# Regrouped gathers, one layout of row copies and another order of layer 1 in a recommender kernel

### Which function is being tuned?

```python
e = stack([tbl_f[ids[:, f]] for f in range(39)], axis=1)      # 1024 x 39 x 16, float32
# as batches of (b, 39, 16): x0 = xk = e
for idx, (W, b) in enumerate([(w0, b0), (w1, b1), (w2, b2)]):
    z = relu(einsum('bhd,bkd,hks->bsd', x0, xk, W) + b[None, :, None])   # 128 outputs s
    if idx != 2:
        xk = z[:, :64, :]
        direct.append(z[:, 64:, :])
    else:
        direct.append(z)
logit = sum(concatenate(direct, axis=1), axis=-1)             # 1024 x 256
h = concatenate([logit, dense_ctx], axis=1)
h = relu(h @ W_top1 + b_top1); h = relu(h @ W_top2 + b_top2)
y = h @ W_top3
```

### What does the change do?

Layer 1 takes its pairs in the order D P D P D P P W W W instead of P D P D P D P W W W. GpSimd issues seven of the ten gathers behind its last low part of layer 1 (pair 6) and one each behind pairs 1, 3 and 5 of layer 2. The five layouts of the copies become one for all tiles: 32 copies of each quad, next to each other, the layout that tiles 14 to 20 had before.

```diff
+COPIES = 32
-LAYOUTS = [
-    (16, 5 * QUAD_COLS + 1024, QUAD_COLS, COLS),
-    (16, QUAD_COLS, 16 * QUAD_COLS, COLS),
-    (32, QUAD_COLS, 32 * QUAD_COLS, COLS),
-    (16, CHUNKS * (COLS + 128), QUAD * (COLS + 128), COLS + 128),
-    (32, 5 * QUAD_COLS + 128, QUAD_COLS, COLS),
-]
-GROUP = -(-TILES // len(LAYOUTS))
...
-KINDS = {1: "PDPDPDPWWW", 2: "WPDPWPDPDP"}
+KINDS = {1: "DPDPDPPWWW", 2: "WPDPWPDPDP"}
+GATHERS_BEHIND = {1: {6: 7}, 2: {1: 1, 3: 1, 5: 1}}
...
-        x0c = nc.dram_tensor("x0c", (TILES, COPY_SPACE), f32, kind="Internal").ap()
+        x0c = nc.dram_tensor("x0c", (TILES, QUADS, COPIES, QUAD * COLS), f32, kind="Internal").ap()
...
             def copy(k):
...
+                half = COPIES // 2
                 for a in range(2):
...
+                    start = rows_of(k, QUAD * a, SCRATCH_ROWS)
+                    quads = bass.AP(start.tensor, start.offset, [[0, half], [2 * QUAD * COLS, QUADS], [1, QUAD * COLS]])
+                    sp.dma_start(x0c[k, :, half * a:half * (a + 1), :].rearrange("q n c -> n q c"), quads).then_inc(s_copied[k % 4], 16)
...
             def spread(k, q):
...
+                copies = x0c[k, q, :, :].unsqueeze(1)
                 r = (QUADS * k + q) % QUAD_RING
...
+                sp.dma_start(x0_rows[:, r, :, :].rearrange("p c s -> p (c s)"),
+                             copies.broadcast_to([COPIES, 128 // COPIES, QUAD * COLS])).then_inc(s_x0[r], 16)
...
                 for la in (1, 2):
                     for j in of_kind(la, "P"):
                         subtract(k, la, j)
-                        gather(k + 4, g)
-                        g += 1
-                for g in range(g, GATHERS):
-                    gather(k + 4, g)
+                        for _ in range(GATHERS_BEHIND[la].get(j, 0)):
+                            gather(k + 4, g)
+                            g += 1
```

More of the change, by code:

```diff
@@ L28 @@
 QUAD_RING = 6
-QUAD_COLS = QUAD * COLS
-LAYOUTS = [
-    (16, 5 * QUAD_COLS + 1024, QUAD_COLS, COLS),
-    (16, QUAD_COLS, 16 * QUAD_COLS, COLS),
-    (32, QUAD_COLS, 32 * QUAD_COLS, COLS),
-    (16, CHUNKS * (COLS + 128), QUAD * (COLS + 128), COLS + 128),
-    (32, 5 * QUAD_COLS + 128, QUAD_COLS, COLS),
-]
-GROUP = -(-TILES // len(LAYOUTS))
-COPY_SPACE = 32 * (5 * QUAD_COLS + 1024)
 GATHER = 128
@@ L205, in build @@
         split_stage = {1: stage[:, 0:2 * n_split[1] * SIZE], 2: stage[:, 2 * n_split[1] * SIZE:2 * (n_split[1] + n_split[2]) * SIZE]}
-        def spread_done(at):
-            return 16 * sum(1 if LAYOUTS[n // QUADS // GROUP][3] == COLS else QUAD for n in range(at % QUAD_RING, at + 1, QUAD_RING))
         block = ctx.enter_context(nc.Block())
@@ L228, in repeat @@
                              bass.AP(once.tensor, once.offset, [[piece, 16], [0, REPEATS], [1, piece]])).then_inc(s_repeated, 16)
[L230 to L240, removed]
             def copy(k):
-                copies, pitch, quad, row = LAYOUTS[k // GROUP]
-                half = copies // 2
+                half = COPIES // 2
                 for a in range(2):
[L247 to L256, removed]
+                    start = rows_of(k, QUAD * a, SCRATCH_ROWS)
+                    quads = bass.AP(start.tensor, start.offset, [[0, half], [2 * QUAD * COLS, QUADS], [1, QUAD * COLS]])
+                    sp.dma_start(x0c[k, :, half * a:half * (a + 1), :].rearrange("q n c -> n q c"), quads).then_inc(s_copied[k % 4], 16)
             def sides(k):
@@ L277, in spread @@
                 if q == 0:
-                    sp.wait_ge(s_copied[k % 4], copied(k))
-                copies, pitch, quad, row = LAYOUTS[k // GROUP]
+                    sp.wait_ge(s_copied[k % 4], 2 * 16 * (k // 4 + 1))
+                copies = x0c[k, q, :, :].unsqueeze(1)
                 r = (QUADS * k + q) % QUAD_RING
[L281 to L287, removed]
+                sp.dma_start(x0_rows[:, r, :, :].rearrange("p c s -> p (c s)"),
+                             copies.broadcast_to([COPIES, 128 // COPIES, QUAD * COLS])).then_inc(s_x0[r], 16)
             sp.dma_start(index_sb[:, :], ids).then_inc(s_ids, 16)
@@ L518, in product @@
                 if la == 1 and j % 2 == 0:
-                    dve.wait_ge(s_x0[at % QUAD_RING], spread_done(at))
+                    dve.wait_ge(s_x0[at % QUAD_RING], 16 * (at // QUAD_RING + 1))
                 if j == 0:
```

### Where does the old version spend its time?

The page is one execution under the profiler, slowest core; times in us unless marked ns, Lnnn a source line. Parts: engine busy times, 40 slices in busy tenths (PEclk is TensorE's granted clock), DMA queues, the critical chain, the costliest instruction groups (busy, mean ns, idle before and its releaser), DMA issues.

```text
span 1423.5 us, 12756 instructions
## 1 busy us (share of the span) xinstructions
PE 1285.5 (90%) x4188; PEld 787.1 (55%) x4188; DVE 1120.5 (79%) x964; ACT 676.9 (48%) x774; POOL 999.5 (70%) x612
## 2 busy tenths in 40 slices
PE   0739999999999999999999999999999999999998
PEld 0416555555555655565655565565555656556656
DVE  1538889878886988898987698988888698889882
ACT  1215554544454544555454455454544555445552
POOL 6808877767884777877776687777777677765652
PEclk9969999999999999999999999999999999999998
DMA  7978988777888588987656466667777777755310
GB/s 218 193 212 217 219 186 207 196 198 199 219 214 190 146 199 218 222 242 255 248 208 216 136 236 222 221 171 195 208 197 204 210 210 216 244 203 195 137 75 1
DMA packets 97539, 281.29 MB, mean 198 GB/s; under 512 B 13359, under 2 KB 23343, under 8 KB 78464
## 3 DMA queue, kind: packets, MB, share of 16 engines
q1 hardware_dynamic: 87232, 277.82, 68.1%
q0 software_dynamic: 10240, 2.64, 1.8%
HBM read 277.79 MB, written 38.47 MB: 222 GB/s over the span
## 4 chain that ended last, share of the span: by engine, by line
PE 28%; POOL 24%; issue 16%; DMA 14%; DVE 13%; ACT 3%; SPq 2%; ACTq 0%; DVEq 0%; POOLq 0%
POOL low L354 16%; DMA right_sb<-x0t 11%; POOL gathered L343 8%; DVE kept L536 6%; PE z_ps L414 6%; PE z_ps L406 6%; PE z_ps L428 5%; PE z_ps L415 5%; PE z_ps L385 3%; DVE low L546 2%; DVE passing_ps L536 2%; DMA x0t<-gathered 2%; ACT high L623 2%; PE spare_ps L460 1%; DVE right_sb L556 1%
## 5 line engine op out<-in xcount | busy, mean ns | idle before, releaser
L354 POOL TENSOR_TENSOR low<-kept,high 128x1024 fp32r<-128x1024 f32 x288 | 691.1, 2402 | 344.5 <-ACT high L623 311.4
L536 DVE TENSOR_TENSOR kept<-x_rows,z_ps 128x1024 f32<-128x1024 f32 x448 | 534.8, 1211 | 81.1 <-ACT z_ps L626 53.9
L623 ACT ACTIVATE high<-kept 128x1024 fp32r<-128x1024 f32 x288 | 305.1, 1059 | 303.9 <-DVE kept L536 200.3
L414 PE MATMUL z_ps<-high,w_high 128*128 128x512 f32 x960 | 420.2, 438 | 26.4 <-ACT high L623 26.2
L428 PE MATMUL z_ps<-low,w_high 128*128 128x512 f32 x960 | 363.2, 458 | 43.2 <-POOL low L354 43.2
L415 PE MATMUL z_ps<-high,w_low 128*128 128x512 f32 x960 | 390.2, 406 | 0.0
L343 POOL DMA_INDIRECT gathered<-in_table,index_sb x320 | 308.2, 963 | 63.8 <-issue 50.4
L546 DVE TENSOR_TENSOR low<-passing_ps,high 128x1024 fp32r<-128x1024 f32 x192 | 234.0, 1219 | 113.4 <-PE z_ps L428 65.6
L406 PE MATMUL z_ps<-kept,w_whole 128*128 128x512 f32 (+1 forms) x640 | 308.7, 600 | 15.1 <-DVE kept L536 15.1
L428 PEld LDWEIGHTS z_ps<-low,w_high 128*128 128x128 f32 x960 | 180.0, 195 | 174.6 <-issue 92.5
L414 PEld LDWEIGHTS z_ps<-high,w_high 128*128 128x128 f32 x960 | 188.8, 197 | 126.1 <-ACT high L623 53.9
(11 more groups left out here) (22 smaller groups left out, 151.2 us busy)
## 6 DMA issues: line engine op xcount, KB each, us to landing
x_rows<-x0c SPq DMA_DIRECT2D x125, 1024.0 KB, 7.5
right_sb<-x0t SPq DMA_DIRECT2D x32, 1792.0 KB
x_rows<-x0c SPq DMA_DIRECT2D x140, 256.0 KB, 5.9
x0c<-x0t SPq DMA_DIRECT2D x22, 640.0 KB
x0c<-x0t SPq DMA_DIRECT2D x28, 320.0 KB
left_sb<-x0t SPq DMA_DIRECT2D x96, 80.0 KB
x0t<-x0t SPq DMA_DIRECT2D x32, 234.0 KB, 3.0
gathered<-in_table,index_sb POOLq DMA_INDIRECT x320, 6.0
```

The source lines that it names most:

```text
L354: nc.gpsimd.tensor_tensor(low_of(k, la, j), product_of(k, la, j), high_of(k, la, j).bitcast(f32), ALU.subtract).then_inc(s_low_gpsimd[la], 1)
L414: nc.tensor.matmul(z, w_high[la][0:p, 2 * i + n, :], moving, start=(j == 0 and n == 0), stop=False)
L536: nc.vector.tensor_tensor(product_of(k, la, j), rows, xk, ALU.mult).then_inc(s_prod[la], 1)
L623: nc.scalar.activation(high_of(k, la, j), product_of(k, la, j), ACT.Copy).then_inc(s_high[la], 1)
```

### How fast was the old version?

| What | Value |
|---|---|
| Time, median of 3 runs | 1424.59 us (1423.49 to 1425.73) |
| The profiled execution: own time, span | 1425.34 us, 1423.5 us |
| PE (TensorE) busy | 1285.5 us, 90% of the span |
| DVE (VectorE) busy | 1120.5 us, 79% |
| POOL (GpSimd) busy | 999.5 us, 70% |
| ACT (ScalarE) busy | 676.9 us, 48% |
| DMA: moved, mean rate | 281.29 MB, 198 GB/s |
| Low parts on POOL (L354) | 288, mean 2402 ns |
| Gathers on POOL (L343) | 320, mean 963 ns |
| Low parts on DVE (L546) | 192, mean 1219 ns |
| Granted TensorE clock, mean | 0.961 |

### What did the forecast say?

The prediction took GpSimd's chain of low parts and gathers to bound steady tiles, with TensorE's floor at 36.6 us. It summed 1424.6 - 102 (28 tiles x 3.6 us), copies 0, to 1322 us, range 1306 to 1350 us.

### Faster or slower?

New time over old: 0.9263, so faster.

| | before | after |
|---|---|---|
| Time, median | 1425.16 us (4 runs, 1423.49 to 1426.41) | 1320.34 us (4 runs, 1317.63 to 1321.54) |
| Ratio, 95% interval | 1 | 0.9263 (0.9244 to 0.9281) |
| Span of the profiled execution | 1423.5 us | 1319.8 us |
| PE busy; the rest of the span | 1285.5 us; 138.0 us | 1239.6 us; 80.2 us |
| Granted TensorE clock, mean | 0.961 | 0.985 |

The kernel is 7.4% faster. Of the 103.7 us between the two spans, 57.8 are time in which TensorE no longer stands still and 45.9 are shorter TensorE busy time for the same number of matmuls, 4188. Most of the 45.9 goes with the clock: the share of full speed that was not granted comes to 0.039 x 1423.5 = 55.5 us before and 0.015 x 1319.8 = 19.8 us after, an estimated 36 us. The rest is not assigned.

The account below looks back on a forecast made before the run.

Parts of the forecast that it names:

- GpSimd's chain and where the gathers fit: Steady tiles: low parts and gathers starve TensorE; seven gathers need at most 8.9 us of GpSimd's 10.88 us idle between layers.
- the period: Steady tile: 40.44 us falls to 36.8 us, from 36.64 us in tiles without gathers plus a little leak.
- the copies as "say 0 in sum": Copy layout: a few us saved in first tiles, a few lost at the start; DMA share about 0.67, not binding.
- 28 tiles x 3.6 us: Tiles with gathers: each shortened by 3.6 us through the change, 102 us in all.
- the order of layer 1: Layer 1: new order parts two adjacent GpSimd low parts across the tile boundary, adding no work; no size given.
- the gathers cost 3.8 us a tile in today's places: Gathers behind GpSimd's low parts: 3.8 us a tile above TensorE's own floor of 36.6 us.
- The slower case: Bunched gathers stretch to about 2.2 us, delaying layer 2 by 4.5 us a tile: about 1445 us; chance of slower 0.03.

### Why was the prediction right in its number, and where its sum was not?

**The time.** 1322 us were predicted and 1320.34 measured. The number holds, but one of its terms was wrong, and others happened to make up for it. That they cancelled to within 2 us is luck.

**The main cause.** Two limits stood within 2 us of each other: GpSimd's chain of low parts and gathers, 40.4 us a tile, and the DMA time of the spreads (the loads of the row copies over the 128 partitions) in tiles 0 to 13, which had 16 copies, 41.0 to 42.3 us. TensorE's own work is 36.7 to 36.9 us. The gain of 105 us needs both limits gone. Starting from the kernel before, regrouped gathers alone gave 48.2 us (1425.63 to 1377.41), the one layout of 32 copies alone 24.4 us (to 1401.2), and the two together 112.2 us (to 1313.41): 39.6 us more than the sum of the two.

**Right: GpSimd's chain and where the gathers fit.** The prediction said that a low part of 2.4 us and a gather of 0.96 us follow each other and starve TensorE, and that seven gathers of at most 8.9 us fit in an idle stretch of 10.88 us. They take 8.45 us, TensorE waits for no low part of GpSimd any more, and 1.11 us are left over. The waits of TensorE in the kernel before (us in total, times, longest):

```profile
PE z_ps L428 <- POOL low L354: 43.2, 26, 2.1
```

**Right: the period, but not what was added to it.** It was taken from the last tiles of the kernel before, which have no gathers: 36.64 us, plus a little for the three gathers that stay in layer 2, 36.8. Measured: 36.90. The three gathers add nothing: with the old order of layer 1, regrouped gathers and the one layout, a tile takes 36.7 us with gathers and without. The rest is the new order's: in it a tile takes 36.9 us with gathers and without. The windows of one period, before and after (period us, PE busy; then granted clock, DMA share, GB/s at the end):

```profile
691.27:731.71 40.44, 38.58 (x125) 23.87 (x124) 34.86 (x31) 20.62 (x23) 31.24 (x19) 0.96 0.63 224
```

```profile
607.50:644.40 36.90, 36.73 (x125) 22.87 (x125) 34.70 (x31) 20.72 (x24) 31.07 (x19) 1.00 0.70 239
```

Of the 3.54 us, 1.69 are idle time of TensorE and 1.85 are shorter busy time of the same work: the granted clock was 0.96 before and is 1.00. In the kernel before, TensorE waited 1.42 us for a low part and 0.44 us for a high one, and soon after that matmuls took 0.63 us instead of 0.39 (timeline of PE):

```profile
712.70 0.73 PE L428 MATMUL z_ps<-low,w_high 128*128 128x512 f32 x2 [1.42 <-POOL low L354]
713.88 0.50 PE L414 MATMUL z_ps<-high,w_high 128*128 128x512 f32 x1 [0.44 <-ACT high L623]
...
714.45 0.39 PE L414 MATMUL z_ps<-high,w_high 128*128 128x512 f32 x1
...
715.75 0.63 PE L414 MATMUL z_ps<-high,w_high 128*128 128x512 f32 x1
```

A short stall thus costs about twice its length in this period. Over whole runs the figure is similar: measured against the kernel after, the kernel before has 1.8 us more span for each us more in which TensorE stands still (103.7 over 57.8), and the kernel after with the five old layouts put back 1.7 (60.1 over 35.6). The Trainium skill, page "TensorE: Matmul & The Clock Gate", section "Part 1: The HAM clock gate", says that the throttled state is the default and that activity releases the throttle; the trace agrees, with the clock at 0.91 in the stretch of 20 us around this stall and at 1.00 in the periods of the kernel after. Because the prediction took a whole period from tiles without stalls, it had the clock's share in it without naming it.

**Wrong: the copies as "say 0 in sum".** This is the step that failed. With the five old layouts put back into the kernel after, it takes 1379.9 us, 59.6 us more; in the kernel before, the one layout alone gives 24.4 us. The profile before showed it: DMA was 14% of the chain, and the DMA engines had busy shares of 0.81 and 0.83 from 60 to 640 us. The prediction read these shares only for what they would become under the new layout, 0.67, which was right (0.67 measured, 640 to 930 us). It did not ask where a tile would stand if only GpSimd were relieved. In tiles 0 to 13, spreads ran at about 220 GB/s with the DMA engines full, and in the kernel before with regrouped gathers alone the load for layer 0 that is issued behind five of them landed 20 us later. Tiles 21 to 27 had 16 copies too, but with space between the rows and four smaller DMAs for each spread; they moved 274 GB/s and, with the gathers regrouped and the new order, took 36.9 us. So it was not every layout with 16 copies that cost time.

**Why the sum came out all the same.** It priced the gain as 28 tiles x 3.6 us (40.44 - 36.8 = 3.64, so 102 us) from the 40.44 us of one tile, which is a tile with 32 copies, and gave all of it to the gathers. Between the first and the last of the 32 ReLUs behind layer 1 the kernel before took 1282.0 us and the kernel after 1184.1, 97.9 us less; the first comes 8.2 us earlier (97.5 to 89.3 us), and what follows the last is 2.4 us longer: 103.7 us. The earlier start is the layout's, which the sum had set down as a small cost: with the one layout alone the first ReLU comes at 88.9 us. The first thirteen periods gained 4.0 to 5.9 us each instead of 3.6, apart from the two around a perceptron batch. Against that, the period that holds a perceptron batch hardly shrank, three times from 50.4 to 49.6 us.

**Missing: the order of layer 1.** The prediction said that it adds no work and gave it no price. It is a second remedy for GpSimd's limit. With the old places of the gathers and the one layout, the order alone took the kernel from 1401.2 to 1348.98 us; with the gathers regrouped it costs, 1313.41 to 1320.34 us. So putting only the gathers of the kernel after back to their old places costs 28.6 us (1348.98 us), not the 102 us of the sum, and "the gathers cost 3.8 us a tile in today's places" was true of the old order alone: in the new order they cost 1.3 us a tile (38.17 against 36.90).

**The slower case** of the prediction, that bunched gathers stretch each other to 2.2 us, did not come: one starts every 1.25 us.

### What carries over to other kernels?

Price a change against the next limit, not against the stage's floor alone: for every group of tiles ask what holds the period if the limiter is relieved, and read that from stretches in which the limiter is absent. When a change has several parts, parts that cure the same wait don't add, and parts that cure different waits, one hidden under the other, add up to more than their sum; undoing or applying them one at a time tells which is which. A part whose cure is no longer needed can cost a little: here the fastest kernel of all, 1313.41 us, was the one without the new order.

### What did the runs show of the hardware?

- Spreading 1 MB over 128 partitions from 32 copies in HBM, each read for 4 partitions, lands after 5.3 us (median from issue, with other spreads under way), at 371 GB/s with the DMA engines full; from 16 copies, each read for 8, after 10.8 us, at 215 GB/s with the engines just as full. The kernel with 16 copies in place of 32 took 118 us longer (one run). From 16 copies whose rows of 2 KB lie 2.5 KB apart, with four DMAs of 256 KB for each spread, it was 274 GB/s, again with the engines full. Whether the spacing or the smaller DMAs make that difference is not shown. A busy share of 1.0 does not say at what rate the bytes move.
- The copying DMAs, whose outermost dimension is half the number of copies, had a DMA share of 0.99 with 16 rows outermost and of 0.52 with 8. Windows of the kernel with 32 copies, then of that with 16 (last columns: DMA share, GB/s):

```profile
612.00:614.00 2.00, 2.00 (x10) 1.47 (x9) 2.00 (x3) 0.19 (x1) 2.00 (x2) 1.00 0.99 327
```

```profile
644.00:646.00 2.00, 2.00 (x6) 0.82 (x5) 2.00 (x3) 0.00 (x0) 0.00 (x0) 1.00 0.52 144
```

  The Trainium skill, page "DMA: Bandwidth & Descriptors", section "Why a DMA increments its semaphore by 16 and not by 1", says that the number of engines is the largest up to 16 that divides the slowest dimension of both sides; the share of 0.52 against 0.99 agrees.
- A gather behind another gather on GpSimd starts every 1.25 us (0.94 us and 0.30 us of issue), and seven in a row did not slow each other.
